# A tile's quantized transposition moved one place later, and behind the pair's matmuls in the feed-forward steps

### What is the reference?

```python
def layer(x):                                   # x: 4 x 4096 x 1024, f32
    x = layernorm(x + attn(x))
    return layernorm(x + ffn(x))

def attn(x):
    xp = x @ W_in + b_in
    Bx = (xp @ W_B + b_B) @ B_mat               # 16 states
    ig, fg = sigmoid(xp @ W_ig + b_ig), sigmoid(xp @ W_fg + b_fg)
    hs = scan(h = fg * h + ig * Bx)             # along the sequence
    y = tanh(hs @ C_mat + (xp @ W_D + b_D))
    return layernorm(y @ W_out + b_out + xp) * gamma + beta

def ffn(x):                                     # quantized weights: ternary
    h = act_quant(x) @ weight_quant(w1).T       # act_quant: per row, to 8 bits
    h = silu(depthwise_conv1d(h, conv_w) + conv_b)
    return act_quant(h) @ weight_quant(w2).T
```

### What was edited?

The transposition of a tile's quantized rows is put at place 13 instead of 12, in both stages; ScalarE's copy of it follows at place 14 instead of 13, and the feed-forward steps that may hold ladder pieces are 33 instead of 32. In the feed-forward steps both of TensorE's ladder pieces, the transposition of a tile and that of its quantized rows, stand behind the `ps_s` broadcast and the pair's matmuls of the step instead of ahead of them.

```diff
-LADDER_STEPS = 32
+LADDER_STEPS = 33
...
-    QT_PLACE = 12
+    QT_PLACE = 13
...
             q, u = L - 1, i - M2_STEP
-            if i < LADDER_STEPS and tile_piece(NSLOT + i, 0) is not None:
-                pe_transposes(pe, tile_piece(NSLOT + i, 0))
-            if i < LADDER_STEPS and tile_piece(NSLOT + i, QT_PLACE) is not None:
-                pe_qt(pe, tile_piece(NSLOT + i, QT_PLACE))
             if p == MXP + 1 and 0 <= q < NG:
                 pe.wait_ge(mx_v, 3 * q + 2)
...
             if L < NG:
                 pe_m1(pe, L, p)
+            if i < LADDER_STEPS and tile_piece(NSLOT + i, 0) is not None:
+                pe_transposes(pe, tile_piece(NSLOT + i, 0))
+            if i < LADDER_STEPS and tile_piece(NSLOT + i, QT_PLACE) is not None:
+                pe_qt(pe, tile_piece(NSLOT + i, QT_PLACE))
             if 0 <= u - 1 < NP * NG:
                 pe_m2(pe, u - 1, 1)
```

### What did one profiled run look like?

The page is one execution under the profiler, slowest core; times in us unless marked ns, Lnnn a source line. Parts: engine busy times, 40 slices in busy tenths (PEclk is TensorE's granted clock), DMA queues, the critical chain, the costliest instruction groups (busy, mean ns, idle before and its releaser), DMA issues.

```text
span 1230.5 us, 26330 instructions; the slowest of 8 cores (1226.1 to 1230.5 us)
## 1 busy us (share of the span) xinstructions
PE 1105.7 (90%) x8622; PEld 846.9 (69%) x8622; DVE 815.4 (66%) x1502; ACT 793.2 (64%) x1248; POOL 230.6 (19%) x375
## 2 busy tenths in 40 slices
PE   5988899999999999999998576799999999999987
PEld 4446788888888898888887354466666656566633
DVE  4227544352435658375654988789898989898960
ACT  4137528677664747657563866878787878787842
POOL 0024011121112535354440210000000000000011
PEclk9989999999999999999999887899999999999999
DMA  8568557778662867867659110111111111201011
GB/s 248 171 204 266 194 172 232 258 226 272 192 212 76 243 190 216 246 208 248 189 163 279 49 52 27 34 55 43 53 45 52 45 51 42 55 19 52 26 44 68
DMA packets 85302, 169.74 MB, mean 138 GB/s; under 512 B 31796, under 2 KB 48855, under 8 KB 85168
## 3 DMA queue, kind: packets, MB, share of 16 engines
q1 hardware_dynamic: 77520, 146.60, 39.3%
q10 hardware_dynamic: 7648, 21.47, 5.0%
HBM read 138.41 MB, written 29.64 MB: 137 GB/s over the span
## 4 chain that ended last, share of the span: by engine, by line
PE 57%; DVE 15%; issue 14%; ACT 11%; DMA 1%; ACTq 1%; DVEq 1%; POOL 1%; SPq 0%; POOLq 0%
PE ps_a L714 9%; PE ps_a L715 9%; PE ps_a L716 9%; PE ps_o L769 8%; PE ps_m L788 7%; DVE sc_a L1103 3%; DVE hpre L1122 3%; DVE rmax L1166 2%; DVE sc_a L1111 2%; PE ps_a L684 2%; PE ps_a L686 2%; PE ps_a L685 2%; ACT sc_a L1435 2%; PE ps_tr L591 1%; PE ps_tr L569 1%
## 5 line engine op out<-in xcount | busy, mean ns | idle before, releaser
L788 PE MATMUL ps_m<-r1qg,w1q 128*128 128x258 bf16 x2048 | 257.8, 282 | 20.7 <-DVE hpre L1122 20.7
L788 PEld LDWEIGHTS ps_m<-r1qg,w1q 128*128 128x128 fp8e4 x2048 | 204.1, 100 | 75.0 <-issue 25.7
L769 PE MATMUL ps_o<-w2q,hq_b 128*128 128x512 fp8e4 x1024 | 242.3, 381 | 12.1 <-DVE o_t L1183 9.6
L769 PEld LDWEIGHTS ps_o<-w2q,hq_b 128*128 128x128 bf16 x1024 | 98.7, 98 | 119.6 <-issue 25.6
L1435 ACT ACTIVATE sc_a<-hpre,s_convb,s_cw 128x256 f32<-128x256 f32 x256 | 139.0, 590 | 64.9 <-DVE hpre L1122 61.5
L714 PE MATMUL ps_a<-X_hi,Wout_hi 128*128 128x256 bf16 (+1 forms) x448 | 121.9, 272 | 3.6 <-DVE X_lo L1077 3.6
L714 PE MATMUL ps_a<-pB_h,WD_hi 128*128 128x256 bf16 (+1 forms) x448 | 122.0, 272 | 0.4 <-DVE pB_l L1070 0.4
L715 PE MATMUL ps_a<-X_lo,Win_hi 128*128 128x256 bf16 (+1 forms) x448 | 122.0, 272 | 0.0
L715 PE MATMUL ps_a<-X_lo,Wout_hi 128*128 128x256 bf16 (+1 forms) x448 | 122.0, 272 | 0.0
L715 PE MATMUL ps_a<-pB_l,WD_hi 128*128 128x256 bf16 (+1 forms) x448 | 122.0, 272 | 0.0
L714 PE MATMUL ps_a<-X_hi,Win_hi 128*128 128x256 bf16 (+1 forms) x448 | 121.9, 272 | 0.0
(11 more groups left out here) (173 smaller groups left out, 2128.7 us busy)
## 6 DMA issues: line engine op xcount, KB each, us to landing
stream<-w1t_f SPq DMA_DIRECT2D x64, 512.0 KB, 6.4
stream<-w2t_f SPq DMA_DIRECT2D x64, 512.0 KB, 4.7
stream<-xo_fm SPq DMA_DIRECT2D x16, 520.0 KB, 5.9
stream<-xq_fm SPq DMA_DIRECT2D x16, 520.0 KB, 4.7
xtm<-x_tm ACTq DMA_DIRECT2D x16, 512.0 KB
r_hbm<-ab ACTq DMA_DIRECT2D x16, 512.0 KB
o_t<-r_hbm SPq DMA_DIRECT2D x16, 512.0 KB, 3.3
out_tm<-o_t SPq DMA_DIRECT2D x16, 512.0 KB, 2.6
```

The lines of the kernel that those rows point to most:

```text
L769: mm = pe.matmul(ps_o[:, nh * 512:(nh + 1) * 512], hq_b[g % 2][:, c * GW + si * 128:c * GW + si * 128 + 128], w2q[:, c * H + nh * 512:c * ...
L788: mm = pe.matmul(ps_m1[n % 2][:, i * 512:i * 512 + HW], w1q[:, c * DH + m * 128:c * DH + m * 128 + 128], r1qg[L % 2][:, c * RQW + 1:c * RQ ...
```

### What were the times without the change?

| | before |
|---|---|
| time, median of 3 | 1231.49 us |
| profiled execution | 1232.13 us, span of the slowest core (core 5) 1230.5 us |
| TensorE busy | 1105.7 us (90%) |
| VectorE busy | 815.4 us (66%) |
| ScalarE busy | 793.2 us (64%) |
| TensorE busy, 600 to 660 us | 59.81 of 60.00 us |
| TensorE / VectorE / ScalarE busy, 700 to 720 us | 9.80 / 15.43 / 11.62 of 20.00 us |
| TensorE / VectorE / ScalarE busy, 800 to 900 us | 93.70 / 92.48 / 75.92 of 100.00 us |

### Did it help?

Change in run time: -0.36%.

The changed kernel takes 1227.84 us (median of 20 runs) against 1232.12 us for the kernel before in the same 20 rounds: a ratio of 0.9964, 95% interval 0.9953 to 0.9974, 4.4 us faster. Some executions of every kernel here ran with some of the cores at a lower clock; they are left out of the ratios, and of all times from here on. The profiled execution of after is the second longest of the 17 that are left (1223.8 to 1231.3 us), so what its slowest core shows is near the worst and not the usual case.

A forecast was written before the change was run, and what follows sets the result against it. TensorE was taken to set the pace to about 655 us, VectorE and ScalarE in the first 32 feed-forward steps; 2 + 4 + 0.5 + 4 = 10.5 us gained gave 1221 us, 8 in 10 between 1213 and 1229.

The forecast's parts named there:

- 8.5 us in the feed-forward steps: Feed-forward steps: moving the pair's matmuls ahead of three waiting transpositions was to gain 4.0, 0.5 and 4 us.
- 2 us in the attention stage: Attention stage: the even tiles' transposition stops waiting for t_s, 4.1 us; the copy's later place leaves 2 us net.
- strongest way to slower: Attention stage: later copy delays each group's last X_lo by 1.9 us, 11 us; ScalarE eats feed-forward gain: 1242 us; slower 0.04.
- The pair ahead of the first transposition: Feed-forward steps, 10.60 us hold: with the pair ahead, VectorE's eviction finds its data ready, 4.0 us gained.
- The second: Feed-forward steps, 8.21 us hold: ps_s matmuls precede the pair in either order, so the wait only changes name; 0.5 us.
- The third: Feed-forward steps, 6.71 us hold waiting for ScalarE's q_b; ScalarE is itself on the chain, so 4 us counted.
- The gain is kept to the end: Later feed-forward steps: bound by TensorE, they should keep the gain; no separate size given.

### Why was the prediction right in the feed-forward steps and wrong in the attention stage?

The main cause of the measured 4.4 us: the feed-forward steps became about 10 us shorter on every core (570.6 to 560.3 us from the last attention matmul to the end, mean of the cores), and the attention stage became longer, by 5.1 us on average and 8.7 us on the latest core of the profiled execution (last matmul at 657.6 and at most 660.8 us before, 662.7 and at most 669.5 us after), since ScalarE's copy of the transposed tile went into the slot that already held the other tile's square, right ahead of the group's last tanh. The forecast was 10.5 us gained: 8.5 us in the feed-forward steps, which came, and 2 us in the attention stage, where 5 us were lost. With the feed-forward part alone the kernel took 1220.8 and 1223.3 us; with the attention part alone 1240.5 us; with all of the change but ScalarE's copy left in its old place 1217.4 to 1221.0 us. The two parts alone don't add up to the whole exactly (9 us gained and 9 us lost against 4.4 us gained); probably since the loss is that of the slowest core and differs from execution to execution: the change's own runs span 1223.8 to 1231.3 us. For the median core they come nearer: 10.2 us gained and 2.4 us lost, 6.0 us gained with both.

- **Attention stage: 2 us gained was forecast. This step failed.** TensorE's wait for t_s, VectorE's reading of the buffer that two tiles share, 4.1 us in all, did go. The forecast set some 2 us against it for the later copy, without looking at what else stands in the copy's new slot. The other tile's square stands there, 1.13 us, and with the copy's 1.00 us the last tanh comes 4.53 us behind the one before it, not 2.97 us. So TensorE's wait for X_lo, the low half of the tanh results, is at least 1.2 us in each of six groups, where it was mostly 0.3 us. That alone is 6 us on the core that waited least (7.8 us against 1.8 us before), and the copy's place is the cause: with it put back, and TensorE's transposition left at its later place, the waits of the first groups are 0.3 us again. The forecast had this as its strongest way to slower, with a chance of 0.04: the last X_lo later by 1.9 us in six groups, 11 us, and ScalarE taking back the feed-forward gain. The first half was the mechanism at work (the attention part alone cost 9 us); the second did not happen.
- **What the forecast did not have: the clock.** Before, the granted clock was 1.00 from 211 to 655 us on all eight cores. With the change it fell on every core at least once, on seven of them behind the third group, where the longer wait for X_lo is followed by one of 0.93 us for other values (`tsum`) that TensorE had before, too. The stretch of 350 to 360 us by busy time of each engine and granted clock (the third value from the right), core 5, before and after:

```profile
350.00:360.00 10.00, 8.76 (x80) 7.39 (x78) 2.68 (x5) 7.77 (x13) 1.58 (x6) 1.00 0.97 313
...
350.00:360.00 10.00, 7.85 (x58) 6.02 (x56) 2.52 (x5) 6.93 (x11) 1.57 (x6) 0.84 0.96 311
```

  With waits of 0.30 and 0.93 us the clock stayed at its upper level, 2.4 GHz; with 1.22 and 0.93 us it fell to the lower, 1.2 GHz, and some 17 matmuls started 0.21 us apart and not 0.11, 1.7 us lost. It does not fall each time: the eighth core kept its clock there (and lost it once behind a wait of 2.09 us, 0.83 at 570 to 580 us), and so did three cores with the attention part of the change alone. On the core that waited least this closes the sum: 6.0 us of longer waits for X_lo, less 4.1 us, and 1.7 us for the clock are 3.6 us; its attention loop became 3.2 us longer (448.4 us against 445.1 to 445.4 us on the three cores that waited least before). With the attention part alone, on a core whose clock did not fall, 6.4 us less 4.1 us are 2.3 us, and the loop was 2.4 us longer (447.6 against 445.2 us).
- **What the forecast did not have: the loads.** In groups 4 to 6 ScalarE waits for weight loads, 8.0 us on the slowest core and 0.9 to 6.5 us on the other seven (390 to 604 us); before it was 1.5 us at most on any core. Before, the copy was done between two loads; now it comes behind both, so a late load and the copy add up ahead of the last tanh. The waits for X_lo there reach 5.4 us, and all six of over 2.2 us come right behind such a wait for a load. With the copy put back ScalarE still waited up to 5.5 us a core for loads, but no wait for X_lo was over 2.5 us. With the loads of that pass cut to half the cores lay within 2.3 us in one run, but 4.6 to 5.8 us apart in three others. Why the loads came later on two cores than on the rest stays open.
- **What the longest waits cost besides.** The slowest core's attention loop is 7.6 us longer than that of core 5, which waited less (458.5 against 450.9 us, first to last matmul of W_out), yet it waits for X_lo only 3.9 us longer (13.9 against 10.0 us up to 660 us). Most of the rest goes with the clock. The stretches around and behind two long waits, slowest core and core 5:

```profile
core 1: us, PE busy (x) PEld busy (x) DVE busy (x) ACT busy (x) POOL busy (x), PEclk, DMA share, GB/s
435.00:445.00 10.00, 10.00 (x87) 8.59 (x86) 3.62 (x7) 6.75 (x6) 3.25 (x7) 0.93 0.57 166
505.00:515.00 10.00, 7.72 (x56) 6.21 (x57) 2.73 (x6) 7.15 (x9) 2.63 (x7) 0.83 0.69 270
...
core 5: us, PE busy (x) PEld busy (x) DVE busy (x) ACT busy (x) POOL busy (x), PEclk, DMA share, GB/s
435.00:445.00 10.00, 10.00 (x95) 9.18 (x93) 3.25 (x6) 5.77 (x8) 3.12 (x3) 1.00 0.83 235
505.00:515.00 10.00, 10.00 (x94) 9.19 (x92) 3.25 (x6) 5.80 (x7) 3.12 (x3) 1.00 0.83 252
```

  With the same 10.00 us busy the slowest core issued 87 matmuls and core 5 issued 95. TensorE had stood idle for 5.42 us before the first of these stretches, and for 3.26 us up to 507.28 us in the second; behind both waits matmuls took 0.42 us each, then 0.27 us again. From 211 to 661 us 49 matmuls of the slowest core ran at the lower level and 17 of core 5; at 0.10 us each the 32 more make 3.3 us of the 3.7 us. The Trainium skill, page "TensorE: Matmul & The Clock Gate", section "What's actually happening", says that the throttled level is the default and that activity releases it; the rows agree, 0.93 and 0.83 with the long waits on the slowest core, 1.00 where core 5 was busy throughout.
- **Feed-forward steps: 8.5 us forecast, 10.3 us measured. Right in kind, term by term.** Three transpositions of quantized rows had held TensorE with the step's pair of hidden blocks stuck behind them. The pair ahead of the first transposition was sized at 4.0 us and brought 4.5: VectorE's wait for that pair, 4.43 us, vanished. The second was sized at 0.5 us and brought nothing: the wait moved to the broadcast into `ps_s`, 10.98 us there. The third was sized at 4 us, a share of its 6.71 us that the forecast did not work out, and brought 4.5 us in its step and about 1 us more soon after: VectorE's evictions on core 5 run 3.5 us ahead of those of the kernel before at step 29, 8.0 us at step 30 and 9.0 us at step 32.
- **The gain is kept to the end.** As forecast: core 5 is 9.0 us ahead at step 32, 9.7 us at step 33 and 9.7 us at the end (1230.5 to 1220.8 us).

### What carries over to other kernels?

When a piece is moved a slot later on one engine, look at what already stands in that slot on every engine that must follow it, and at the next thing that a critical engine waits for there; here the transposition could move, and its copy could not. A wait in front of independent work is cured by putting the work ahead or by moving the wait a step, and one of the two gave most of the gain here (7 or 9 us, 10 us with both). Where the slowest of eight cores counts, look at what fills the time between two loads: here a piece of 1.0 us moved behind both, and on the slowest core late loads came on top of it. And look at the granted clock behind a wait that a change makes longer: 0.9 us more of waiting was followed here, on seven of eight cores, by 1.7 us lost to slower matmuls.

### What was not expected of the hardware?

The cores of one execution, which lay within 2.4 to 6.0 us of each other before, lay 3.6 to 12.0 us apart with the change, and single cores ended 6 us behind the rest with the same program: ScalarE waiting 4.09 us for a load on one core, a wait of 5.42 us of TensorE behind it, and then a stretch at a granted clock of 0.93. Nor was it expected that the clock would fall on seven of eight cores behind waits of 1.22 and 0.93 us close together, where it fell on none behind 0.30 and 0.93 us. The median core gained 6 us (1227.6 to 1221.6 us, median over the comparable runs), the slowest only 4.4.
